# Combine weights of a mixture-of-experts layer: spread over partitions by DMA instead of by one-hot products

**Profiler page.** The page is one execution under the profiler, slowest core; times in us unless marked ns, Lnnn a source line. Parts: engine busy times, 40 slices in busy tenths (PEclk is TensorE's granted clock), DMA queues, the critical chain, the costliest instruction groups (busy, mean ns, idle before and its releaser), DMA issues.

```text
span 149.5 us, 3850 instructions; the slowest of 8 cores (148.2 to 149.5 us)
## 1 busy us (share of the span) xinstructions
PE 134.2 (90%) x1488; PEld 100.6 (67%) x1488; DVE 112.6 (75%) x260; ACT 91.0 (61%) x171; POOL 77.8 (52%) x88
## 2 busy tenths in 40 slices
PE   5999865999579999897999997999999998999971
PEld 5998642787356767574677775776776775677750
DVE  4876999983679988955556997766888857429993
ACT  7658651379954624468777894813625447888820
POOL 7847089253283693386636630653745163566610
PEclk9999998579999999999999999999999999999997
DMA  4899980699999210040004192920100000000003
GB/s 142 183 202 199 335 279 17 162 200 229 257 296 249 76 48 4 0 118 2 4 0 114 51 214 56 201 75 0 57 0 0 0 13 0 4 7 4 0 4 140
DMA packets 20848, 14.75 MB, mean 99 GB/s; under 512 B 6751, under 2 KB 18910, under 8 KB 20830
## 3 DMA queue, kind: packets, MB, share of 16 engines
q1 hardware_dynamic: 19822, 11.95, 34.0%
q10 hardware_dynamic: 1008, 2.56, 5.8%
HBM read 9.27 MB, written 3.77 MB: 87 GB/s over the span
## 4 chain that ended last, share of the span: by engine, by line
PE 58%; DVE 23%; ACT 8%; issue 5%; DMA 2%; SPq 1%; POOL 0%; ACTq 0%; DVEq 0%; POOLq 0%
PE pR L631 8%; PE pR L632 7%; PE pR L633 7%; PE pR L647 6%; PE pC L734 5%; PE pF L697 5%; DVE RD L1260 5%; PE pO L631 3%; PE pR L814 3%; PE pF L791 3%; PE pO L632 3%; PE pO L633 3%; DVE O L1261 3%; DMA QS<-MT 2%; DVE NM L1207 2%
## 5 line engine op out<-in xcount | busy, mean ns | idle before, releaser
L542 POOL TENSOR_TENSOR HL<-HID,HH 128x512 fp32r<-128x512 f32 x34 | 43.7, 1286 | 45.9 <-ACT HH L1015 45.9
L1007 ACT ACTIVATE SG<-pR 128x512 f32<-128x512 f32 x34 | 20.3, 597 | 39.6 <-PE pR L633 39.4
L631 PE MATMUL pR<-xh,gu_hi 128*128 128x512 f32 x68 | 30.5, 449 | 5.5 <-DVE HID L1228 2.9
L1238 DVE TENSOR_TENSOR HID<-HID,pC 128x512 f32<-128x512 f32 x32 | 21.9, 685 | 9.6 <-PE pC L734 9.6
L1228 DVE TENSOR_TENSOR HID<-pR,SG 128x512 f32<-128x512 f32 x34 | 23.4, 689 | 6.9 <-PE pR L633 4.4
L633 PE MATMUL pR<-xh,gu_lo 128*128 128x512 f32 x68 | 27.8, 408 | 0.0
L632 PE MATMUL pR<-xl,gu_hi 128*128 128x512 f32 x68 | 27.6, 406 | 0.0
L1207 DVE TENSOR_REDUCE NM<-pF 128x4 f32<-128x512 f32 x32 | 20.7, 687 | 5.5 <-PE pF L697 5.5
L1015 ACT ACTIVATE HH<-HID 128x512 fp32r<-128x512 f32 x34 | 21.3, 628 | 0.0
L1023 ACT ACTIVATE PT<-pF 128x512 f32<-128x512 f32 x32 | 17.5, 597 | 5.5 <-PE pF L791 5.3
L631 PEld LDWEIGHTS pR<-xh,gu_hi 128*128 128x128 f32 x68 | 13.3, 196 | 10.8 <-issue 4.5
(11 more groups left out here) (138 smaller groups left out, 201.5 us busy)
## 6 DMA issues: line engine op xcount, KB each, us to landing
w_raw<-w_experts ACTq DMA_DIRECT2D x6, 384.0 KB, 5.4
QS<-q_dram SPq DMA_DIRECT2D x4, 384.0 KB, 7.2
KS<-k_dram SPq DMA_DIRECT2D x4, 384.0 KB, 7.6
KS<-k_dram SPq DMA_DIRECT2D x4, 288.0 KB, 8.1
k_dram<-KP SPq DMA_DIRECT2D x4, 256.0 KB, 4.9
w_raw<-w_experts SPq DMA_DIRECT2D x2, 384.0 KB, 7.4
KS<-maskb SPq DMA_DIRECT2D x2, 384.0 KB, 6.5
q_dram<-QP SPq DMA_DIRECT2D x2, 384.0 KB, 4.9
```

What stands on the lines that cost most here:

```text
L542: pool.tensor_tensor(HL[:, n % HH_SLOTS, :], HID[:, n % HID_SLOTS, :], HH[:, n % HH_SLOTS, :].bitcast(f32), ALU.subtract).then_inc(s_hl, 1)
L631: nc.tensor.matmul(dst, hi, m_hi, start=start, stop=False)
L1007: nc.scalar.activation(silu_at(n), gate_bank(n)[:, :], ACT.Silu).then_inc(s_sg, 1)
L1238: v.tensor_tensor(h, h, pC[:, :], ALU.mult).then_inc(s_hid, 1)
```

**Timings so far.**

| | before |
|---|---|
| time, median of 3 runs | 151.81 us (151.71 to 152.72) |
| span of the profiled execution, slowest core | 149.5 us |
| PE, DVE, ACT, POOL busy | 134.2, 112.6, 91.0, 77.8 us |
| share of the chain of waits: PE, DVE, ACT | 58%, 23%, 8% |
| DMA moved | 14.75 MB, mean 99 GB/s |
| PE busy in 45 to 60 us, 60 to 75 us, 75 to 90 us | 15.00, 13.40, 14.93 us |

**Reference program.**

```python
def _ffn(h):                        # h: layer-normed tokens [T, 128], E = 32 experts, I = 64
    scores = sigmoid(h @ gate_w.T)  # sc = scores + bias; best 4 of 8 groups, best 8 experts
    ...
    tkw = take_along_axis(scores, tki, axis=1)
    tkw = tkw / (tkw.sum(-1, keepdims=True) + 1e-20) * 2.5
    combine = (one_hot(tki, E) * tkw[..., None]).sum(1)          # [T, E]
    g = silu(einsum('th,eih->tei', h, w_gate))
    u = einsum('th,eih->tei', h, w_up)
    routed = einsum('tei,ehi->th', g * u * combine[:, :, None], w_down)
    shared = (silu(h @ sh_gate.T) * (h @ sh_up.T)) @ sh_down.T
    return routed + shared

out = x + attention(xn) + _ffn(xn)  # xn = layernorm(x); attention: window of 64 keys,
                                    # softmax over the window positions, 16 heads of 8
```

**Change tried.** The combine weights stay in float32. VectorE writes them in the order block, expert, tile; in step 7 (before: step 10) they are transposed through PSUM into CT, two DMAs store CT to memory (c_dram; per block 32 experts by 512 tokens), and for each pair two DMAs read one expert's row for both blocks and write it to 64 partitions each: 512 KB per pair into CB, a ring of three pairs. VectorE multiplies HID by CB in place of pC. The split on GpSimd, the selection matrix on ScalarE and the 32 one-hot products on TensorE are gone. The bank of pC becomes pR3, a fourth gate/up bank. The first unit is weighted in step 11, not 10; between the attentions three units are weighted in four steps, not two in three; the ring of HID has 15 slots, not 18; GpSimd takes the low parts of a unit one step later (weighs_on_pool is false for every unit, so GpSimd weights none).

```diff
--- before.py
+++ after.py
@@ -58,7 +58,9 @@
     GU_SLOTS = 2
     D_SLOTS = 6
     UPC = CHUNK * NBLK
-    HID_SLOTS = 18
+    HID_SLOTS = 15
+    C_SLOTS = 3
+    C_FIRST = 3
     HH_SLOTS = 4
     NU = SEQ * NQ
     WARM_UP = (20, 3, 2)
@@ -66,11 +68,9 @@
     ATT_AT = {19: 0, 33: 1}
     PARTS_AT = 7
-    COMBINE_AT = 4
-    SELECT_AT = 7
     HIGH_AT = {0: 1, 4: 2, 9: 3, 13: 4, 17: 5, 21: 6, 25: 7, 28: 8}
-    FIRST_WEIGHTED = 10
-    PACE = ((1, 1), (1, 0, 1), (2,))
+    FIRST_WEIGHTED = 11
+    PACE = ((1, 1), (1, 0, 1, 1), (2,))
     BURST_WEIGHTED = 8
     DOWN_LAG = 3
     BURST_LAG = 3
@@ -112,13 +112,17 @@
     assert wk == UNITS, wk
     down_tail = list(range(dk, UNITS))
+    def weighs_on_pool(w):
+
+        return w < SH * NBLK and weighted_step[w] not in ATT_AT and False
+
     BEFORE = [("x", 0), ("x", 1), ("q", 0), ("k", 0), ("q", 1), ("k", 1), ("r", 0)]
     V_AT = {5: (0, 0), 6: (0, 1), 20: (1, 0), 21: (1, 1)}
-    ROWS_AT = {10: [("c", 0)], 17: [("m", 0)], 30: [("m", 1)]}
+    ROWS_AT = {7: [("c", 0)], 17: [("m", 0)], 30: [("m", 1)]}
     MAX_FROM = {9: 0, 22: 1}
     MAX_STEP = 2
     MAX_AT = {n + i: (b, MAX_STEP * i, MAX_STEP * (i + 1))
...
@@ -230,10 +233,10 @@
         def bank(name):
             return ctx.enter_context(nc.psum_tensor(name, [P, 512], f32))
-        pR0, pR1, pR2, pO0, pO1, pC, pF0, pF1 = (
-            bank(n) for n in ("pR0", "pR1", "pR2", "pO0", "pO1", "pC", "pF0", "pF1"))
-        pR, pO, pF = (pR0, pR1, pR2), (pO0, pO1), (pF0, pF1)
-        before_bank = dict(zip(BEFORE, (pF0, pF1, pR1, pR2, pO0, pO1, pC)))
+        pR0, pR1, pR2, pR3, pO0, pO1, pF0, pF1 = (
+            bank(n) for n in ("pR0", "pR1", "pR2", "pR3", "pO0", "pO1", "pF0", "pF1"))
+        pR, pO, pF = (pR0, pR1, pR2, pR3), (pO0, pO1), (pF0, pF1)
+        before_bank = dict(zip(BEFORE, (pF0, pF1, pR1, pR2, pO0, pO1, pR3)))
         s_xl = [sem(f"x{b}_loaded") for b in range(NBLK)]
         s_wf = sem("front_weights_loaded")
...
@@ -338,23 +341,34 @@
         def attention_bank(b, piece):
             step = att_step(b)
-            return (gate_bank(step + 1), gate_bank(step), up_bank(step))[piece]
+            return (gate_bank(step + 1), up_bank(step + 1), gate_bank(step))[piece]
         def gate_bank(n):
-            return pR[2 * n % 3]
+            return pR[2 * n % 4]
         def up_bank(n):
-            return pR[(2 * n + 1) % 3]
+            return pR[(2 * n + 1) % 4]
         def up_read(n):
             return s_h1, n + 1
+
+        def weighted_by(n, pool):
+
+            return sum(weighs_on_pool(w) == pool for w in range(n + 1))
         def silu_at(n):
             return SG[:, n % 2, :]
         def hidden_done(n):
-            return (s_hid, n + 1) if n // NBLK < SH else (s_h1, n + 1)
+            if n // NBLK == SH:
+                return s_h1, n + 1
+            pool = weighs_on_pool(n)
+            return (s_hid, s_hidp)[pool], weighted_by(n, pool)
+
+        def spread_loaded(j):
+
+            return s_cb[j % C_SLOTS], 2 * 16 * (j // C_SLOTS + 1)
         def low_done(c):
@@ -443,6 +457,24 @@
                     sp.dma_start(QS[M_ROW + a:M_ROW + a + 1, :, :],
                                  MT[a * H:(a + 1) * H, :]).then_inc(s_mr, 16)
+            def combine_rows():
+
+                sp.wait_ge(*used("c", 0))
+                for b in range(NBLK):
+                    sp.dma_start(c_dram[b].rearrange("e (t q) -> (e t) q", q=P), CT[:, b, :]).then_inc(s_ct, 16)
+
+            def spread_combine(*experts):
+
+                for j in experts:
+                    if j >= C_SLOTS:
+                        for w in range((j - C_SLOTS) * NBLK, (j - C_SLOTS + 1) * NBLK):
+                            sp.wait_ge(*hidden_done(w))
+                    for half in range(2):
+                        e = 2 * j + half
+                        sp.dma_start(CB[half * I:(half + 1) * I, j % C_SLOTS, :, :],
+                                     c_dram[:, e, :].rearrange("b (a t) -> a b t", a=1)
+                                     .broadcast_to([I, NBLK, TB])).then_inc(s_cb[j % C_SLOTS], 16)
+
             def store(b):
                 sp.wait_ge(s_fa, b + 1)
@@ -476,12 +508,17 @@
             sp.wait_ge(s_kid, 16 * len(sum(K_ROWS, ())))
             for s in range(SEQ):
                 load_stacks(0, s)
+            combine_rows()
             store_parts(1, *range(NPART))
+            sp.wait_ge(s_ct, 16 * NBLK)
+            spread_combine(*range(0, C_FIRST))
             sp.wait_ge(*filled("x", NBLK - 1))
             for b in range(NBLK):
                 sp.dma_start(XR[:, b, :], x_t[b]).then_inc(s_xr, 16)
+            spread_combine(3, 4, 5)
             max_rows(0)
+            spread_combine(6, 7, 8)
             sp.wait_ge(s_pst[1], 16 * NPST)
             for s in range(SEQ):
@@ -489,7 +526,10 @@
                 own = slice(s * L, (s + 1) * L)
                 sp.dma_start(QS[M_ROW:M_ROW + 3, :, own], QS[M_ROW + 3:M_ROW + 6, :, own]).then_inc(s_stk[1][s], 16)
                 load_stacks(1, s)
+                spread_combine(9 + s)
+            spread_combine(11, 12, 13)
             max_rows(1)
+            spread_combine(14, 15)
             for b in range(NBLK):
                 store(b)
@@ -525,16 +565,13 @@
                 pool.wait_ge(s_ki, 3)
                 pool.tensor_tensor(kip[:, 2, :], kir, kip[:, 1, :], ALU.subtract).then_inc(s_ki, 1)
-            def route_parts():
-
-                pool.wait_ge(s_rw, 1)
-                pool.tensor_copy(MRP[:, :, 0, :], MR[:, :, :]).then_inc(s_cw, 1)
-                pool.wait_ge(s_cw, 1)
-                pool.tensor_tensor(MS[:, :, :], MR[:, :, :], MRP[:, :, 0, :], ALU.subtract).then_inc(s_cw, 1)
-                pool.wait_ge(s_cw, 2)
-                pool.tensor_copy(MRP[:, :, 1, :], MS[:, :, :]).then_inc(s_cw, 1)
-                pool.wait_ge(s_cw, 3)
-                pool.tensor_tensor(MRP[:, :, 2, :], MS[:, :, :], MRP[:, :, 1, :], ALU.subtract).then_inc(s_cw, 1)
+            def weigh(n):
+                j, b = divmod(n, NBLK)
+
+                pool.wait_ge(s_h1, n + 1)
+                pool.wait_ge(*spread_loaded(j))
+                h = HID[:, n % HID_SLOTS, :]
+                pool.tensor_tensor(h, h, CB[:, j % C_SLOTS, b, :], ALU.mult).then_inc(s_hidp, 1)
             def low(n):
@@ -598,18 +635,27 @@
                     pool.memset(V[:, :, i * P:(i + 1) * P].rearrange("p u (g y) -> p u g y", y=HG * DH)[:, :, :, d0:d0 + DH],
                                 1.0).then_inc(s_const, 1)
+            lows = []
             for n in range(UNITS):
                 if n in HIGH_AT:
                     weights_low(HIGH_AT[n])
                 if n == 0:
                     values_cleared()
-                if n == COMBINE_AT:
-                    route_parts()
                 for w in weighted_at[n]:
+                    if weighs_on_pool(w):
+                        weigh(w)
+                for w in lows:
                     low(w)
+                lows = list(weighted_at[n])
+                if n in ATT_AT:
+                    for w in lows:
+                        low(w)
+                    lows = []
                 if n == PARTS_AT + 1:
                     front_part3(1, 0)
                     front_part3(1, 1)
+            for w in lows:
+                low(w)
         @block.tensor
         def _(pe):
@@ -711,28 +757,13 @@
             def combine_rows(b):
-                dst = fill("c", b)[:, :].bitcast(bf16)
-
-                pe.wait_ge(s_identb, 1)
-                pe.wait_ge(s_cw, 4)
-                for t in range(NTA):
-                    last = nc.tensor.transpose(dst[0:3 * E, t * P:(t + 1) * P],
-                                               MRP[:, t, :, :].rearrange("p a e -> p (a e)"), identb[:, :])
+                dst = fill("c", b)
+
+                pe.wait_ge(s_rw, 1)
+                for i in range(NBLK):
+                    last = nc.tensor.transpose(dst[:, i * P:(i + 1) * P],
+                                               flat(MR)[:, i * P:(i + 1) * P], ident[:, :])
                 last.then_inc(s_fr, 1)
-
-            def combine_broadcast(n):
-                j, b = divmod(n, NBLK)
-                if j == SH:
-                    return
-                if n == 0:
-                    pe.wait_ge(s_sel, 4)
-
-                    pe.wait_ge(*used("c", 0))
-                else:
-
-                    pe.wait_ge(s_hid, n)
-                nc.tensor.matmul(pC[:, :], SEL[:, j * P:(j + 1) * P], CTP[:, b * TB:(b + 1) * TB],
-                                 start=True, stop=True).then_inc(s_cb, 1)
             def gate(n):
                 j, b = divmod(n, NBLK)
@@ -742,7 +773,7 @@
                     pe.wait_ge(s_xhl, b + 1)
                 if n >= 2:
-                    pe.wait_ge(*up_read(n - 2))
+                    pe.wait_ge(s_sg, n - 1)
                 elif n == 1:
                     pe.wait_ge(*read("k", 0))
                 if n - 1 in ATT_AT:
@@ -755,11 +786,11 @@
```

(57 more changed lines are left out.)

**Predicted.** TensorE, 90% busy, was taken to set the pace over most of the span; +3 us at step 11, -1.2, about -2 in each attention and -2.5 between gave -4.7 us, or 147.0 us (143.0 to 151.5).

**Outcome.** New time over old: 1.081, so slower.

The changed kernel takes 163.84 us (163.49 to 164.87) against 151.81 us: ratio 1.081, 95% interval 1.074 to 1.088, so 12 us slower. The profiled execution spans 162.1 us on its slowest core; its cores lie between 156.6 and 162.1 us, where those of before lay between 148.2 and 149.5 us. In some executions some cores show a lower granted clock and take some per cent longer; only executions and cores without that are compared here.

What follows compares the result with a forecast made beforehand.

Steps and rivals of the forecast that it cites:

- The first wait: Step 11: first spread pair lands at 49 us, VectorE wants it at about 45; everything stops some 5 us, sum +3 us.
- Later spreads are asked for several steps ahead and should be hidden: Sync queue's spreads after the first pair: requested several steps before use, so no wait was added to the sum for them.
- The gain of the products: TensorE without 32 one-hot products: -1.2 us after step 11, about -2 us per attention, -2.5 us in the steps between.
- the stage of the maxima: Steps before the first attention: VectorE costs about 2.75 us per step, little more than 0.24 us winnable each; -1.2 us.
- The steps between: Steps between the attentions: the one-hot products gone from TensorE give -2.5 us.
- the second attention: Last attention: about -2 us, though it ends in VectorE's normalising, which stays.
- The multiplication does not keep its 685 ns: VectorE's 32 weighting multiplications: the prediction kept them at 685 ns each after the change.
- ScalarE's stage: ScalarE holds the chain at 36 to 43 us; the selection matrix, 35.98 to 38.06 us, goes: 2 us less.
- The strongest way to the other side: 8 MB of spreads land late; VectorE waits 10 us at the start and again in the first attention: 155 us.

**Why the prediction was wrong.**

The forecast was 147.0 us (143.0 to 151.5) with faster the likeliest; the kernel took 163.84 us against 151.81.

**The main cause.** The transfers that spread the combine weights, 512 KB for each pair of experts, arrive too late, and VectorE works in program order. The first is wanted at 42 us and used at 52.54 us: VectorE waits 10.7 us, and for 7 us no engine works. With the first three pairs not spread and all else of the change kept, the kernel took 152.2 us, 11.6 us less. With no spread at all its four cores with a granted clock of 0.97 or more took 145.0 to 145.7 us, against 159.1 us for the median core of the changed kernel and 148.4 us before. By the median core the sum is:

| step | us | from |
|---|---|---|
| 31 of 32 one-hot products gone | -4.7 | 148.4 to 143.7 |
| multiplication with both operands in SBUF | +1.5 | 143.7 to 145.2 |
| banks, earlier transposes, no selection matrix, new pace | 0 | 145.2 to 145.1 |
| spreads of the 13 later pairs | +4.8 | 145.1 to 149.9 |
| spreads of the first three pairs | +9.2 | 149.9 to 159.1 |

The median core of the changed kernel lay between 158.5 and 160.0 us in its four executions, so the last term is uncertain by some 1 us. The metric takes the slowest core, and the cores of the changed kernel lie 5.5 us apart, those of before 1.3 us; that is the rest of the 12 us. The 0 hides two things. The kernel of before with 31 products left out and a tile in SBUF as operand is the one to compare with. Against it the changed kernel without spreads has won 4.2 us by step 12, and it loses 1.8 us of them in the first attention and 2.2 us behind it. What in the changed schedule (later weightings, the pace of the weightings, the four banks, GpSimd's low parts one step later) takes these 4 us was not tried.

**The first wait: right in kind, wrong in size, and the largest part of the miss.** The prediction let the first spread land at 49 us behind the stores of the second block and VectorE want it at 45 us, a stall of some 5 us and a net loss of 3 us there. It landed at 52.5 us, and VectorE stood ready at 41.9 us, since the steps ahead of it had become faster; so the gain of that stage went into the wait. Without this stall the changed kernel would still not have been faster (152.2 us). The estimate took 6.2 us for the landing of a 256 KB load; the first spreads took some 9 us, with the 16 engines busy 0.85 of the time between 45 and 52 us and moving only 130 GB/s. With 64 different rows of an input read in place of one expert's row 64 times, the first six landed in 6.1 to 7.1 us, near the estimate, and the wait was 8.6 us instead of 10.7. That the repeated row is the cause is likely, not shown, as the tensor was another too. The rest is not taken apart further. The prediction also did not price TensorE's clock. After the stall it was granted 0.52 for 8 us, near its level of 1.2 GHz, where a matmul costs 0.43 us on the chain and not 0.23. But VectorE was busy for 7.46 of these 8 us and set the pace: from the first weighting to the copy of the maxima the median core took 16.0 us, and 15.5 us where the first three pairs were not spread. So that fall of the clock cost about 0.5 us.

**"Later spreads are asked for several steps ahead and should be hidden": wrong, 4.8 us.** That is what the 13 later pairs cost by the median core, with the first three not spread. Two of them were not hidden. The sync queue issues in program order, and the sixth pair's spread waits for its ring slot, that is for a unit which VectorE weights only after the last maxima. Behind it stood the copy of the maxima, which sets the start of the attention: from ScalarE's copy to the first exponential 10.0 us passed, before 7.4. Issued ahead of that spread it took 6.8 us, and the kernel 158.5 us, 5.4 us less (3.5 us by the median core). That copy was on the path already; the prediction named it as a bound on the gain, and did not ask what the change put in front of it. The second is the eighth pair. Its slot comes free in the attention itself, and its units are weighted there too: VectorE waited 4.2 us for it, ahead of the normalising. With the copy in time that wait shrank to about half a microsecond.

**The gain of the products: right in kind, too large.** Forecast were 7.7 us in the later stages: 1.2 at the maxima, 2 in each attention and 2.5 in the steps between. Leaving 31 of the 32 products out of the kernel before gave about 5 us (146.75 us). In the stage of the maxima VectorE sets the pace, as the prediction said, and the gain by the copy of the maxima was 0.8 us, and 1.4 us by the first exponential. On core 0 the first attention gave 1.6 us and the second 0.6 us. The steps between gave 1.1 us, not 2.5: that term and the second attention were mis-sized most.

**The multiplication does not keep its 685 ns.** The prediction carried that time over. With both inputs in SBUF it takes 1049 ns on average, since it ends only 0.55 us after a GpSimd operation that is under way; in the kernel of before with one of its 32 products left, a change of that operand alone (1072 ns, no transfers) cost the median core 1.5 us. The Trainium skill says why on the page "SBUF — State Buffer", section "SBUF: two separate sides": the two engines hold a shared pair of ports in turn. These 1.5 us were lost up to the end of the first attention: behind it both kernels with one product need 53.0 us, whichever operand they read. The changed schedule without spreads needs 55.2 us there. Whether it brings the long multiplications together with GpSimd's work at a worse place was not tried.

**ScalarE's stage gave more than the 2 us forecast.** At step 12 the changed kernel was 4.4 us ahead on core 0. It was 1.1 us ahead at step 7 already, and 3.4 us at step 8: between them lay the selection matrix and its one-hot copies, now gone (34.32 to 36.97 us). The copy of the transposed weights takes 0.41 us, not 1.03. The stall then took it all.

**The strongest way to the other side was the one that came.** It was put as spreads so late that VectorE waits 10 us at the start and again in the first attention, ending at 155 us. All slower outcomes together had a chance of 0.11. The first wait was 10.7 us and the second 4.2 us. The kernel ended 9 us later than that. The copy of the maxima, which this path left out, is 3 us of them; the rest is not taken apart.

Open: what the 8.6 us are made of that stay when other rows are read; how much of the 5.9 us won that way is the repeated row and how much the other tensor; what in the changed schedule costs 4 us behind the first exponential; and what a start without the stall would give together with the earlier copy, which was not run.

**What to carry to other kernels.**

When a product on the busiest engine is replaced by a transfer, price the first use, not the mean: when can its data exist, what is already in its queue, when will its first consumer be ready if the steps before it become faster too, and what does that consumer hold up if it works in order. A transfer that waits for a ring slot blocks everything issued behind it in the same queue, so put what is on the critical path ahead of it; here one line of order was worth 5.4 of 12 us (3.5 by the median core). Moving an operand from PSUM to SBUF is not free for VectorE while GpSimd is busy: 0.68 us became 1.05.

**What the hardware showed that I had not expected.**

- A VectorE multiplication of two SBUF tiles and a GpSimd subtraction of SBUF tiles did not overlap: 1.37 us and 1.48 us instead of 0.68, each ending 0.55 us after GpSimd's. GpSimd's operations grew too, from a mean of 1286 ns to 1373 ns, and from 1287 to 1375 ns with nothing changed but VectorE's operand.
- While VectorE waited for the first spread, the 16 engines were busy and moved little. On the slowest core they were busy 0.85 of the time from 45 to 52 us at 130 GB/s, and 1.04 at 257 GB/s in the 8 us behind. From 46 to 48 us it was 79% at 75 GB/s; the other cores moved 54 to 184 GB/s in these 2 us. Of the 116 packets there 75 were under 2 KB, so not packets of the spreads, and the low rate is not theirs alone:

```profile
DMA packets 116, 0.15 MB, mean 75 GB/s; under 512 B 11, under 2 KB 75, under 8 KB 116
## 3 DMA queue, kind: packets, MB, share of 16 engines
q1 hardware_dynamic: 116, 0.15, 79.2%
```
- Behind a stall TensorE ran at a lower clock, 0.52 for 8 us behind the first and 0.76 for 12 us behind the second. Behind the first that cost about 0.5 us, since VectorE set the pace there.
